# Building the transposed feature table in superstep 1 instead of 2, with the column supersteps from 2 on

### Which function is being tuned?

```python
h = relu(layernorm(x))
W = einsum('rb,bio->rio', comp, basis)
msgs = einsum('ni,rio->nro', h, W)[src, edge_types]
agg = segment_sum(msgs, dst, num_segments=6250)
g = gelu(agg + h @ loop_w + h_bias + h)
out = x + layernorm(g) * ln_gamma + ln_beta
```

### What was edited?

The first superstep with columns and rows is 2 in place of 3. The superstep that turns the table is the one ahead of it: 1 in place of 2. The loads of the first five blocks, which were issued in the superstep before the one that turns, now go out in superstep 1 with the others. One plain superstep thus becomes one with columns and rows, of which there are 22 in place of 21.

```diff
-    COL0 = 3
+    COL0 = 2
     BUILD = COL0 - 1
...
                 for s in range(1, COL0):
                     for k in range(BLOCKS):
-                        if s == (BUILD - 1 if k < STAGES else BUILD):
+                        if s == (max(1, BUILD - 1) if k < STAGES else BUILD):
                             load_block(k)
                     store_and_load(s)
```

### What did one profiled run look like?

The page is one execution under the profiler, slowest core; times in us unless marked ns, Lnnn a source line. Parts: engine busy times, 40 slices in busy tenths (PEclk is TensorE's granted clock), DMA queues, the critical chain, the costliest instruction groups (busy, mean ns, idle before and its releaser), DMA issues.

```text
span 1892.2 us, 49628 instructions
## 1 busy us (share of the span) xinstructions
PE 1250.1 (66%) x7975; PEld 1148.3 (61%) x7975; DVE 1191.2 (63%) x7020; ACT 1186.7 (63%) x8670; POOL 1408.2 (74%) x1508
## 2 busy tenths in 40 slices
PE   2386686658567676676585676676756756666666
PEld 1375575657556566566575665565755756656656
DVE  6974146676666666666766666666667656666663
ACT  4753227567575676685665766766857657667563
POOL 7777777777777777777777777777777777777772
PEclk9997788789787788797887878877978878888788
DMA  9735743444444444434444444344344444443441
GB/s 333 254 107 143 207 122 109 125 119 115 124 116 116 124 112 121 124 109 124 116 117 125 116 116 124 111 123 124 108 124 115 117 125 117 116 124 108 124 124 50
DMA packets 114705, 242.46 MB, mean 128 GB/s; under 512 B 30295, under 2 KB 64866, under 8 KB 114448
## 3 DMA queue, kind: packets, MB, share of 16 engines
q0 software_dynamic: 71312, 194.78, 36.2%
q1 hardware_dynamic: 41876, 39.06, 6.6%
q10 hardware_dynamic: 1260, 6.40, 0.8%
HBM read 227.31 MB, written 12.81 MB: 127 GB/s over the span
## 4 chain that ended last, share of the span: by engine, by line
ACT 41%; issue 17%; DVE 12%; PE 11%; POOL 7%; ACTq 6%; SPq 2%; DVEq 2%; DMA 2%; POOLq 0%
ACT early L946 32%; PE p_sum L710 9%; POOL gath L591 6%; ACTq L938 5%; DVE early L1275 3%; DVE typ_comp L1135 3%; ACT L831 3%; ACT acc L915 2%; SPq L510 2%; ACT L827 1%; DVEq L1262 1%; DMA early<-h_table 1%; DVE M L1159 1%; PE p_out L660 1%; DVE y_nt L1081 1%
## 5 line engine op out<-in xcount | busy, mean ns | idle before, releaser
L591 POOL DMA_INDIRECT gath<-h_table,src_now x1420 | 1342.5, 945 | 432.8 <-issue 425.2
L710 PE MATMUL p_sum<-M,gath 128*128 128x128 f32 x6400 | 906.5, 310 | 461.8 <-DMA gath<-h_table 132.1
L710 PEld LDWEIGHTS p_sum<-M,gath 128*128 128x128 f32 x6400 | 881.0, 224 | 492.6 <-issue 355.1
L946 ACT COPY early<-hT 128x2 f32 x8064 | 786.7, 190 | 219.9 <-issue 219.5
L1275 DVE TENSOR_TENSOR early<-hT,p_wide 128x2 f32<-128x2 f32 x5376 | 408.2, 152 | 49.0 <-issue 46.3
L1254 DVE TENSOR_TENSOR acc<-acc,p_sum 128x256 f32 x269 | 113.2, 421 | 460.5 <-PE p_sum L710 245.7
L1159 DVE TENSOR_TENSOR M<-here,p_wide 128x768 f32<-128x768 f32 x269 | 256.5, 954 | 9.2
L660 PE MATMUL p_out<-basis_sb,acc 128*128 128x256 f32 (+1 forms) x784 | 193.3, 404 | 19.0 <-DVE acc L1254 18.9
L915 ACT COPY acc<-acc 128x2048 f32<-128x2048 f32 x24 | 45.6, 1901 | 251.7 <-DVE acc L1254 251.7
L660 PEld LDWEIGHTS p_out<-basis_sb,acc 128*128 128x128 f32 (+1 forms) x784 | 158.1, 203 | 49.3 <-issue 24.5
L1149 DVE TENSOR_TENSOR here<-dloc,p_wide 128x192 f32<-128x192 f32 x269 | 94.1, 350 | 32.0 <-issue 30.3
(11 more groups left out here) (111 smaller groups left out, 617.2 us busy)
## 6 DMA issues: line engine op xcount, KB each, us to landing
gath<-h_table SPq DMA_DIRECT2D x2688, 1.0 KB
gath<-h_table,src_now POOLq DMA_INDIRECT x1420
hT<-in_x SPq DMA_DIRECT2D x8, 768.0 KB, 10.2
h_table<-hT ACTq DMA_DIRECT2D x8, 768.0 KB, 7.5
x_nt<-in_x SPq DMA_DIRECT2D x48, 128.0 KB
h_nt<-h_table SPq DMA_DIRECT2D x48, 128.0 KB
early<-h_table SPq DMA_DIRECT2D x48, 128.0 KB, 3.6
out<-y_nt SPq DMA_DIRECT2D x48, 128.0 KB, 2.6
```

The source lines that it names most:

```text
L591: pool.indirect_dma_start(to, None, table, bass.IndirectOffsetOnAxis(ap=index, axis=0)).then_inc(semaphore, 16)
L710: last = nc.tensor.matmul(p_sum[j % MS][:, half * P:(half + 1) * P], rows_at(s, j)[:, t, half * P:(half + 1) * P], M[:, j % MS, t, :, :].r ...
L946: done = nc.scalar.copy(gT[i][:, :, e:e + 1], hT[:, :, bass.ds(at[k], 1)])
```

### How long did it take before?

| | us |
|---|---|
| median of 3 runs | 1889.28 (1889.21 to 1896.17) |
| the profiled execution's own time | 1893.97 |
| its span | 1892.2 |
| GpSimd busy | 1408.2 (74%) |
| TensorE busy | 1250.1 (66%) |
| VectorE busy | 1191.2 (63%) |
| ScalarE busy | 1186.7 (63%) |

### Faster or slower?

The kernel needs nearly the same time, 0.39% more.

The changed kernel takes 1897.61 us in the median (1892.64 to 1904.3, 11 runs), the kernel before 1890.94 us (1889.21 to 1896.17, 11 runs). The ratio is 1.0039, with a 95% interval of 1.0027 to 1.0051: slower by 0.4%. The medians are 6.7 us apart, where some 17 us were forecast (1906 against 1889.3). The time lies inside the stated range of 1893 to 1913, but within 0.5% of the kernel before, which had been given a chance of 0.08. The profiled execution took 1896.69 us, its span is 1894.8 us.

The account below looks back on a forecast made before the run. The prediction took the consumers, paced by ScalarE's shifts, to bound the loop: 1889.3 us plus 74.6 - 56.5 = 18.1 gave 1907.4, taken as 1906 for a slightly quicker loop, range 1893 to 1913 us.

Parts of the forecast that it names:

- the forecast's own cause: Consumers, setting the end in the loop, swap a plain superstep of 56.5 us for a column one of 74.6: 18.1 us more.
- GpSimd should stall once on its full ring: GpSimd, up to 52 us ahead of the consumers by then, was to stand still once; no time was added for it.
- The consumers' sum: Superstep 1 with table 99.9 us, ending at 220.7; superstep 2 ending at 299.3, superstep 3 near 373.9 against 355.9.
- the loop's pace of 74.6 us: From superstep 3 to 23, ScalarE's shifts come 74.6 us apart; the rest of the loop was to move along at that.
- the forecast's 18 us: Over the whole kernel, 74.6 - 56.5 = 18.1 us more, giving 1907.4 us before the slightly quicker loop.
- Six gathers fewer: GpSimd saves 7.5 us, not on what ends last; if gathers held back the consumers in the loop, 1882 us instead.
- the first column superstep: Superstep 2 after the change, taken at 78.6 us as in the kernel before, so ending at 299.3 us.
- slightly quicker: With gathers further ahead, the loop may gain a little, so 1906 us was taken in place of 1907.4.

### Why was the prediction wrong?

**The direction was right, the mechanism was not.** The prediction had the time go up by 17 to 18 us because the consumers (TensorE, VectorE, ScalarE) swap a plain superstep of 56.5 us for one with columns of 74.6 us, and it took GpSimd's gathers, which stayed ahead of the consumers, to be off the path. The time went up by 6.7 us, and the main cause is the gathers. GpSimd issues them one after another for the whole kernel, 1.25 us each, and stood still for 18.4 us: 14.9 us while the table was turned in superstep 1, and 3.4 us at the end of superstep 2. With the six gathers saved (7.5 us) its last gather came 11.0 us later, at 1872.1 us in place of 1861.1, and the chain that ended last runs through the gathers in the later part of the loop (about 1330 to 1728 us). That the sign came out as forecast is luck: the forecast's own cause did not decide the end.

**The step that failed: "GpSimd should stall once on its full ring", at no price.** The stall was foreseen and not put into the sum, because the chain of the kernel before gave the gathers only 6%. But an engine that works without a pause never makes up a stall, and the slack that it could have eaten was small. Call the gathers' line the time at which a kernel ends when only the gathers hold it up. With ScalarE relieved of a twelfth of its column copies, so that the gathers have 47% of the chain, the kernel before fell from 1890.4 us (its median beside that run) to 1888.9 and no further: its gathers' line lay 1.5 us under its end (0.2 to 4.0 by the 95% interval; the two profiled executions are 5.0 us apart). That the gathers stay ahead of the consumers in the loop was thus right for the kernel before, by so little that no stall fitted in. Turning the table in superstep 1 with the columns left where they were, which left the consumers where they were (superstep 2 ended at 277.6 against 277.3 us), took 1906.2 us: 17.8 us of stalls became 15.8 us of time.

**Where the stall comes from could be read from the trace before.** The ring holds nine of a superstep's eleven groups of tiles, so group 9 needs the buffer of group 3, and group 10 that of group 4. In superstep 2 of the kernel before, with the table, GpSimd wanted the buffer of group 3 at 237.0 us and TensorE had freed it at 226.0; it wanted that of group 4 at 244.5, freed at 239.8. The change moves TensorE's side ahead by one superstep of 56.5 us, and GpSimd's side by 66 gathers, 82.5 us. So GpSimd comes 26 us sooner against TensorE, and the margins of 11.0 and 4.7 us turn into a stall of 15 us at group 9 and, counting that one, of some 6 us more at group 10: 21 us as worked out from these rows. Measured there were 14.9 us. Most of the difference is that TensorE had group 4 summed 55.8 us after the shift that opened superstep 1 (120.34 to 176.15 us), where superstep 2 of the kernel before took 62.4 (177.33 to 239.76).

**The consumers' sum had two sizes wrong.** Superstep 1 with the table took 93.6 us, not the 99.9 of superstep 2 before: the table's copies there ran for 46.5 us in place of 53.7. And the loop's pace of 74.6 us was no constant: after the change it was 74.05 us for fifteen supersteps. So the consumers' lag of 15.5 us behind the kernel before, at the end of superstep 2, had shrunk to 3.1 us by superstep 18. There they met the gathers and had to go at 75.03 us. At 74.05 us per superstep they would have ended superstep 23 at 1848.3 us (an estimate: 1478.0 + 5 x 74.05), level with the 1848.1 of the kernel before, so by then nothing of the forecast's 18 us was left. Why the loop was quicker stays open. In five early supersteps (5 to 9) it was 74.1 against 74.5 us, and gathers can't have made that difference, for TensorE waited for them by 0.8 us in all in the changed kernel and not at all before. Later on TensorE waits for gathers in both kernels.

**That the gathers bound the changed kernel from below is shown by taking the stall away.** Without turning the table, the consumers were 36 us ahead after superstep 1, but the kernel took 1878.9 us: 18.7 less than the changed kernel, the size of the stall. With ScalarE relieved in the changed kernel, it took 1899.2 us, no less than without, and stayed 10 us above the kernel before with the same relief.

**The sum that should have stood there.** The gathers' line of the kernel before, 1888.9 us, less 7.5 for six gathers, plus 18.4 for the stalls, is 1899.8 us; measured were 1897.6. The tail makes up for the rest: where the gathers set the end, the kernels whose columns begin with superstep 3 ended 26.4 or 26.5 us after the start of their last gather, those whose columns begin with superstep 2 after 22.6 to 23.0. With these 3.7 us taken off the sum is 1896.1, and the profiled execution took 1896.7. Of the 3.7 us, 2.5 lie behind VectorE's last instruction (7.0 to 7.2 us against 4.5 or 4.6). In that stretch the DMA queue that the profile calls instruction moved three packets in each kernel of the first kind, the last of them behind the last store and some 2 us before the end, and two packets in each of the second kind. Whether this one costs the 2.5 us was not tried.

**What the prediction had right.** Six gathers fewer did not make the kernel faster, and the first column superstep (78.8 us against 78.6) was sized right. The loop was expected to be slightly quicker, and it was.

### What carries over to other kernels?

- When one engine works without a pause from start to end, a low share in the chain that ended last says only that it is a little early now. Work out its own line (first start, count x period, tail) and price every stall that a change gives it at full length, since it wins none back.
- Before work is put into a stage, lay the producer's and the consumer's times for each ring buffer side by side in that stage. A stage that took the work without a stall did so by a margin (here 11.0 and 4.7 us), and another stage has another one.
- Two lines that are nearly level, here 74.6 and 75.0 us per superstep, are tested by making one lighter. Cutting ScalarE's copies by a twelfth bought 1.5 us, which no share on the page tells.

### What did the runs show of the hardware?

The page puts GpSimd at 74% busy in the kernel before, and still it had no time to give: a gather shows 0.95 us and the next one starts 0.30 us after its end, in all six kernels, with nothing that the profile shows between them. 1486 gathers at 1.25 us are 1857 us, from 4.2 us to 1861.1. The Trainium skill ("Perfetto Trace Analysis", section "DMA Instruction — SWDGE (GPSIMD)") says that the interval shown for such an instruction ends when its descriptors are written, not when the data has moved. The trace agrees in so far as the data landed later than the interval's end: in the chain of the kernel before, 2.76 us after the start of a gather whose interval was 0.94 us. Another section of the same page ("Identifying the Most-Contended Engine") judges VectorE, ScalarE and GpSimd by their share of busy time, and has the engine with the highest share optimized first. Here, among these three, that names GpSimd, with 74% against 63% and 63%, though the chain gave it 6%; for TensorE the section goes by other measures.

The stalls in superstep 1 and at the end of superstep 2 came to 18.4, 17.8 and 21.7 us in three kernels that turn the table there with the same code. The changed kernel's times spread over 11.7 us (1892.6 to 1904.3), those of the kernel without the table over 1.6 us (1878.2 to 1879.8). Stalls of unequal length may be what spreads the changed kernel's times, but this was not tried, and the kernel with the table alone moved, which stalls as well, spread over only 3.3 us (1905.3 to 1908.6, four runs). It would take several profiles of the changed kernel.
